# A table of projected node rows kept as three bf16 parts instead of one fp32 row, in a graph convolution on one core

## The edit

`h_table` gets rows of 3 x 256 bf16 numbers (1536 bytes, 1024 before). Each pair of tiles is cut in four steps: ScalarE writes bf16(h * dinv) (`cut`), VectorE writes the fp32 remainder `left` (`over`), ScalarE copies the remainder to bf16 (`cut_again`), and VectorE (11 pairs) or GpSimd (14 pairs) subtracts once more and writes the last part (`rest`). The norms and scales of the last 13 tiles come a turn earlier, the index columns are interleaved with the pairs, and the stores are in nine buffers. In `gather_stage` each product of one fp32 matmul becomes three bf16 matmuls into the same PSUM bank, `hot` is bf16 with another layout, and `msg` has four buffers (GpSimd still runs at most four groups ahead).

```diff
-        self.h_table = dram("h_table", [ROWS, D])
+        self.h_table = dram("h_table", [ROWS, 3 * D], BF16)
...
+                    def rest(j):                                   # GpSimd
+                        w = tiles_of(turns[j])
+                        pool.wait_ge(second_ready, j + 1)
+                        nc.gpsimd.tensor_tensor(third[j % NB][:, 0:w, last_third], left[j % NR][:, 0:w, :], third[j % NB][:, 0:w, second], ALU.subtract).then_inc(pool_third, 1)
...
-                    def scale(i, n=2):                             # ScalarE
-                        c = (i - NE) % NS
-                        act.wait_ge(h_done, i + 1)
-                        after(act, hs_out[c], 16 * ((i - NE) // NS))
-                        for k in range(n):
-                            nc.scalar.activation(hs[c][:, k, :], h_ps[i % NH][:, k, :], ACT.Copy, scale=self.dinv[:, 2 * i + k:2 * i + k + 1]).then_inc(hs_ready, 1)
+                    def cut(j):
+                        ...
+                        after(act, third_out[j % NB], 16 * (j // NB))
+                        for k in range(tiles_of(i)):
+                            last = nc.scalar.activation(third[j % NB][:, k, first], (raw[i] if i < LATE else h_ps[i % NH])[:, k, :], ACT.Copy, scale=self.dinv[:, 2 * i + k:2 * i + k + 1])
+                        last.then_inc(first_ready, 1)
+                    def cut_again(j):
+                        w = tiles_of(turns[j])
+                        act.wait_ge(left_ready, j + 1)
+                        nc.scalar.copy(third[j % NB][:, 0:w, second], left[j % NR][:, 0:w, :]).then_inc(second_ready, 1)
...
-                            last = nc.vector.tensor_scalar(raw[i][:, k, :], (raw[i] if i < LATE else h_ps[i % NH])[:, k, :],
-                                                           self.dinv[:, 2 * i + k:2 * i + k + 1], None, ALU.mult)
-                        last.then_inc(raw_ready, 1)
+                    def over(j):                                   # VectorE
+                        i = turns[j]
+                        dve.wait_ge(first_ready, j + 1)
+                        if j >= NR:
+                            whole(dve, j - NR)
+                        for k in range(tiles_of(i)):
+                            last = nc.vector.scalar_tensor_tensor(left[j % NR][:, k, :], (raw[i] if i < LATE else h_ps[i % NH])[:, k, :],
+                                                                  self.dinv[:, 2 * i + k:2 * i + k + 1], third[j % NB][:, k, first], ALU.mult, ALU.subtract)
+                        last.then_inc(left_ready, 1)
...
-            hot = [s.sb(f"hot{i}", [P, GE, P]) for i in range(NH // 2)]
+            hot = [s.sb(f"hot{i}", [P, P, GE], BF16) for i in range(OWN)]
...
-                        nc.vector.tensor_tensor(hot[b % NH][:, :, :], self.dst_lo[:, ds(GE * g, GE)].unsqueeze(2).broadcast_to([P, GE, P]),
-                                                self.iota[:, :].unsqueeze(1).broadcast_to([P, GE, P]), ALU.is_equal).then_inc(hot_ready, 1)
+                        nc.vector.tensor_tensor(hot[b % NH][:, :, :], self.dst_lo[:, ds(GE * g, GE)].unsqueeze(1).broadcast_to([P, P, GE]),
+                                                self.iota_8[:, :, 0:GE], ALU.is_equal).then_inc(hot_ready, 1)
...
-                            last = nc.tensor.matmul(acc[b % NA][:, :], hot[b % NH][:, c, :], msg[b][:, c, :], start=(c == 0), stop=(c == n - 1))
+                            for i in range(3):
+                                last = nc.tensor.matmul(acc[b % NA][:, :], hot[b % NH][:, :, c], msg[b % NM][:, c, i * D:(i + 1) * D],
+                                                        start=(c == 0 and i == 0), stop=(c == n - 1 and i == 2))
```

More of the change, by code:

```diff
@@ L350, in front_stage @@
         NH = 4
-        NS = 4
+        NR = 4
+        NB = 9
         PAIRS = T // 2
@@ L355, in front_stage @@
         LATE = NE - NH
-        early = list(range(LATE, NE)) + list(range(LATE))
+        turns = list(range(LATE, NE)) + [i for m in range(LATE) for i in (NE + m, m)] + list(range(NE + LATE, PAIRS + 1))
+        by_pool = lambda j: turns[j] < NE
+        so_far = lambda j, pool: sum(by_pool(m) == pool for m in range(j + 1))
+        tiles_of = lambda i: min(2, T - 2 * i)
         XC = 7
@@ L383, in front_stage @@
             hi_hot = [piece(HIGH * HE // 2).bitcast(BF16).rearrange("p (c n k) -> p c n k", c=HE // 2, k=2) for _ in range(2)]
-            hs = [piece(2 * D).rearrange("p (k d) -> p k d", d=D) for _ in range(NS)]
-            raw = [piece(2 * D).rearrange("p (k d) -> p k d", d=D) for _ in range(NE)]
+            left = [hot.rearrange("p c n k -> p (c n k)").bitcast(F32)[:, 0:2 * D].rearrange("p (k d) -> p k d", d=D) for hot in lo_hot + hi_hot]
+            raw = [piece(2 * D).rearrange("p (k d) -> p k d", d=D) for _ in range(LATE)]
             xn = [piece(D) for _ in range(2)]
+            third = [piece(3 * D).bitcast(BF16).rearrange("p (k d) -> p k d", d=3 * D) for _ in range(5)]
+            third += [s.sb(f"third{i}", [P, 2, 3 * D], BF16) for i in range(NB - len(third))]
+            first, second, last_third = slice(0, D), slice(D, 2 * D), slice(2 * D, 3 * D)
             deg1 = s.sb("deg1", [P, T])
@@ L400, in front_stage, with whole @@
             names = """consts_in edges_in rows_in src_in x_in w_in zero_ready zeroed cols reach_ready reach_out reach_in hot_ready hot_used
-                deg_chain spread_ready halves_ready deg_done inv_ready stats_ready var_ready sd_ready rstd_ready shift_ready xn_ready turned_ready xt_kept h_done raw_kept raw_ready hs_ready"""
+                deg_chain spread_ready halves_ready deg_done inv_ready stats_ready var_ready sd_ready rstd_ready shift_ready xn_ready turned_ready xt_kept h_done raw_kept first_ready left_ready second_ready pool_third dve_third"""
             (consts_in, edges_in, rows_in, src_in, x_in, w_in, zero_ready, zeroed, cols, reach_ready, reach_out, reach_in, hot_ready, hot_used,
              deg_chain, spread_ready, halves_ready, deg_done, inv_ready, stats_ready, var_ready, sd_ready, rstd_ready, shift_ready, xn_ready, turned_ready, xt_kept, h_done,
-             raw_kept, raw_ready, hs_ready) = [s.sem(n) for n in names.split()]
-            hs_out = s.sems("hs_out", NS)
-            raw_out = s.sem("raw_out")
+             raw_kept, first_ready, left_ready, second_ready, pool_third, dve_third) = [s.sem(n) for n in names.split()]
+            third_out = s.sems("third_out", NB)
+            def whole(eng, j):
+                eng.wait_ge(pool_third if by_pool(j) else dve_third, so_far(j, by_pool(j)))
             with nc.Block() as block:
@@ L430, in _ @@
                             n += 1
[L432 to L437, removed]
-                        c = (i - NE) % NS
[L439 to L452, removed]
+                    for j, i in enumerate(turns):
+                        w = tiles_of(i)
+                        whole(sp, j)
+                        sp.dma_start(self.h_table[2 * P * i:2 * P * i + w * P, :].rearrange("(k p) d -> p k d", p=P), third[j % NB][:, 0:w, :]).then_inc(third_out[j % NB], 16)
+                    for b in range(NB):
+                        sp.wait_ge(third_out[b], 16 * ((PAIRS + 1 - b + NB - 1) // NB))
                     sp.wait_ge(zeroed, 16 * n)
@@ L475, in _, with both @@
                     paired(pool, lambda i, p, h: scales(i, p), NX)
-                    paired(pool, lambda i, p, h: scales(NX + i, p), AHEAD)
+                    def rest(j):
+                        w = tiles_of(turns[j])
+                        pool.wait_ge(second_ready, j + 1)
+                        nc.gpsimd.tensor_tensor(third[j % NB][:, 0:w, last_third], left[j % NR][:, 0:w, :], third[j % NB][:, 0:w, second], ALU.subtract).then_inc(pool_third, 1)
+                    def both(i):
+                        scales(NX + 2 * i, 0)
+                        scales(NX + 2 * i + 1, 1)
+                    both(0)
+                    both(1)
+                    rest(0)
+                    rest(1)
+                    both(2)
+                    rest(2)
+                    rest(3)
+                    both(3)
+                    rest(5)
+                    both(4)
                     pool.wait_ge(reach_ready, 2)
@@ L480, in _ @@
                         nc.gpsimd.dma_start(self.bounds[k].rearrange("(p c) one -> p (c one)", p=GP), reach[:, k, :]).then_inc(reach_out, 16)
+                    rest(7)
+                    both(5)
+                    rest(9)
+                    scales(T - 1, 0)
                     pool.wait_ge(reach_out, 32)
@@ L483, in _ @@
                         nc.gpsimd.dma_start(self.reach[:, k, :], self.bounds[k].rearrange("g one -> one g").partition_broadcast(P).rearrange("p a g -> p (a g)")).then_inc(reach_in, 16)
+                    for j in range(NH + LATE // 2 + 2, PAIRS + 1):
+                        if by_pool(j):
+                            rest(j)
                 @block.scalar
```

(147 more changed lines are left out.)

## What the kernel has to compute

```python
xn = layernorm(x)
h = xn @ W                                     # 6250 x 256
deg_inv_sqrt = where(deg > 0, rsqrt(max(deg, 1)), 0.0)
norm = deg_inv_sqrt[src] * deg_inv_sqrt[dst]
out = segment_sum(h[src] * norm[:, None], dst)
...                                            # attention, mixture of experts, a second layer
```

## The kernel as it stood

| what | value |
|---|---|
| time of the profiled execution / its span | 2610.39 us / 2608.6 us |
| `dinv` written (L613) | at 105.35 us |
| last scaling of h in `front_stage` ends (L505) | at 133.97 us |
| first / last indirect DMA of the convolution starts (L945) | at 138.1 us / at 1152.5 us |
| last addition into X in the stage ends (L1037) | at 1157.96 us |
| first work of the next stage on VectorE (L1534) | at 1160.26 us |
| busy in 600 to 800 us, of 200 us: TensorE, VectorE, ScalarE, GpSimd | 166.12, 100.61, 42.09, 152.55 us |
| DMA share in the same stretch, bytes moved | 0.35, 102 GB/s |

### Its profile

The page is one execution under the profiler, slowest core; times in us unless marked ns, Lnnn a source line. Parts: engine busy times, 40 slices in busy tenths (PEclk is TensorE's granted clock), DMA queues, the critical chain, the costliest instruction groups (busy, mean ns, idle before and its releaser), DMA issues. The chain is left out here.

```text
span 2608.6 us, 47040 instructions
## 1 busy us (share of the span) xinstructions
PE 2213.6 (85%) x12461; PEld 1822.5 (70%) x12462; DVE 1457.3 (56%) x4032; ACT 827.7 (32%) x2317; POOL 1612.0 (62%) x2089
## 2 busy tenths in 40 slices
PE   7967777788887765668899999899989999995998
PEld 5745566565655544458699999677668888884898
DVE  9865544444555544448422222399978777787111
ACT  2512222222222111125233333256534334431333
POOL 4767777777777777750365555377756666660333
PEclk9988988887789878865999999899989999996999
DMA  5233333333333333342233333132211111111121
GB/s 166 86 111 101 100 101 101 99 103 101 102 102 101 102 100 103 101 123 90 80 108 108 124 124 123 59 116 87 89 57 43 44 46 42 42 42 59 35 36 29
DMA packets 139022, 227.27 MB, mean 87 GB/s; under 512 B 26923, under 2 KB 99456, under 8 KB 138946
## 3 DMA queue, kind: packets, MB, share of 16 engines
q0 software_dynamic: 56240, 142.70, 19.6%
q1 hardware_dynamic: 81186, 82.10, 9.5%
q10 hardware_dynamic: 1520, 1.58, 0.2%
HBM read 174.97 MB, written 51.30 MB: 87 GB/s over the span
## 5 line engine op out<-in xcount | busy, mean ns | idle before, releaser
L945 POOL DMA_INDIRECT all_XN<-h_table,l_srcI x782 | 777.5, 994 | 243.6 <-issue 229.1
L1152 PE MATMUL gcn_acc<-all_XN,gcn_hot 128*128 128x256 f32 x796 | 251.3, 471 | 128.1 <-DMA all_XN<-h_table,l_srcI 107.7
L1152 PE MATMUL gcn_acc<-all_XN 128*128 128x256 f32 x768 | 242.8, 471 | 126.7 <-DMA all_XN<-h_table,l_srcI 106.3
L1152 PEld LDWEIGHTS gcn_acc<-all_XN,gcn_hot 128*128 128x128 f32 x796 | 176.2, 232 | 186.6 <-issue 108.2
L1152 PEld LDWEIGHTS gcn_acc<-all_XN 128*128 128x128 f32 x768 | 168.2, 229 | 182.2 <-issue 95.0
L1848 ACT ACTIVATE moe_hidden<-moe_hid_ps,moe_b 128x128 f32<-128x128 f32 x420 | 131.2, 363 | 281.9 <-PE moe_hid_ps L1929 281.9
L1045 DVE COPY_PREDICATED gcn_last_seen<-gcn_seen_sb,gcn_seen 128x392 f32<-128x392 int32 x98 | 57.7, 589 | 280.5 <-ACT gcn_seen_sb L879 280.4
L1929 PEld LDWEIGHTS moe_hid_ps<-moe_xst,held_held 128*128 128x128 f32 x1680 | 204.3, 193 | 12.0 <-issue 7.4
L1929 PE MATMUL moe_hid_ps<-moe_xst,held_held 128*128 128x128 f32 x1680 | 207.7, 277 | 2.0 <-DVE moe_xst L1869 2.0
L879 ACT COPY gcn_seen_sb<-gcn_seen 128x392 f32<-128x392 f32 x98 | 47.5, 485 | 501.9 <-PE gcn_seen L1159 500.6
L1936 PE MATMUL moe_y_ps<-held_held,moe_hidden 128*128 128x256 f32 x840 | 198.8, 379 | 0.1
(11 more groups left out here) (433 smaller groups left out, 4649.3 us busy)
## 6 DMA issues: line engine op xcount, KB each, us to landing
held_held<-in_e_w SPq DMA_DIRECT2D x32, 512.0 KB
slots_out<-moe_y SPq DMA_DIRECT2D x105, 128.0 KB
all_XN<-h_table,l_srcI POOLq DMA_INDIRECT x782, 2.7
all_X<-in_x SPq DMA_DIRECT2D x7, 896.0 KB, 11.0
rows_table<-all_XN SPq DMA_DIRECT2D x7, 896.0 KB, 4.2
z_table<-held_held SPq DMA_DIRECT2D x49, 128.0 KB
x_table<-all_XN SPq DMA_DIRECT2D x49, 128.0 KB, 1.7
out<-all_X SPq DMA_DIRECT2D x49, 128.0 KB, 1.7
```

The lines of the kernel that those rows point to most:

```text
L945: nc.gpsimd.indirect_dma_start(msg[b][:, c, :], None, self.h_table, bass.IndirectOffsetOnAxis(self.srcI[:, GE * g + c:GE * g + c + 1], 0)) ...
L1152: last = nc.tensor.matmul(acc[b % NA][:, :], hot[b % NH][:, c, :], msg[b][:, c, :], start=(c == 0), stop=(c == n - 1))
```

## Expected

The prediction took GpSimd's gathers to bound the convolution and ScalarE's work the first stage's tail. It summed 2610.3 + 23 (longer tail) - 5 (shorter compare) = 2628 us, with a range of 2606 to 2650.

## Timing with the edit

About level: a run takes 0.32% more time than it did.

The changed kernel took 2616.22 us (median of 9 runs, 2613.39 to 2621.27) against 2608.49 us before (9 runs, 2604.84 to 2610.91): ratio 1.0032, 95% interval 1.0022 to 1.0043. It is slower by 7.7 us. The profiled execution took 2615.57 us, its span is 2613.8 us.

A forecast was written before the change was run, and what follows sets the result against it.

The forecast's parts named there:

- The convolution goes at GpSimd's pace, not TensorE's: Convolution: 782 indirect DMAs of 994 ns plus 229.1 us of issue time set the pace; bf16 matmuls only lengthen TensorE's waits.
- A row grown by half costs GpSimd nothing: Convolution gathers: same GpSimd time per gather despite longer rows; DMA share grows from 0.35 to about 0.5, no limit.
- 5 us back from a shorter compare: Convolution: the bf16 one-hot takes VectorE about half as long, which returns an estimated 5 us.
- 38 us that GpSimd loses above its median: Convolution: 994 against 946 ns per gather, times 782, about 38 us, falling together with VectorE's work.
- The tail grows by 23 us: First stage after `dinv`: cutting all 25 pairs lengthens the tail by about 23 us, so the first gather starts later.
- ScalarE as the tail's limit, with 51.5 us of work: First stage's tail: ScalarE's normalizations, copies and scalings total 51.5 us, where the tail took about 29 us before.
- The sum: Whole kernel: 23 us more in the tail less 5 us back in the convolution, from 2610.3 to 2628 us.

## Afterwards

### Why the prediction was right in its direction and too high in its size

The main cause of the measured 7.7 us is the tail of the first stage: all rows of h are cut into three parts after `dinv` is known, and the first indirect DMA starts 21.9 us later. About half of that (12.3 us) comes back in the convolution, because the bf16 compare on VectorE, which builds the one-hot matrix of targets, holds up GpSimd's gathers (its indirect DMAs) less.

- **The convolution goes at GpSimd's pace, not TensorE's: right.** With three bf16 matmuls for one fp32 matmul TensorE waits longer for rows (259.5 us against 214.1), and the median gather stays at 949 ns (946 before). When only the compare was made slow again, with the bf16 matmuls kept, the stretch of gathers took 1021.6 us, longer than the 1014.4 of the kernel before: nothing of the 12.3 us is left for the matmuls.
- **A row grown by half costs GpSimd nothing: right.** The median gather moved by 3 ns, the DMA share rose from 0.35 to 0.54, and landing from 2.7 to 3.0 us.
- **5 us back from a shorter compare: the step that failed.** The mechanism was right, the size was not. The prediction named 38 us that GpSimd loses above its median, said that they fall together with VectorE's work, and expected the compare to take half as long, yet took only 5 us for it without a sum. The trace before had the price: the compare held up 82 gathers for 26.6 us in all. After the change, 39% shorter (422 against 688 ns), it held up 66 gathers for 10.7 us. Of these 15.9 us back, 5.4 went to the other one-hot compare, which held up as many gathers as before but for longer. All in all GpSimd's gathers lost 25.2 us instead of 37.7, 12.5 less, and the stretch was 12.3 us shorter.
- **The tail grows by 23 us: measured 21.9, in part by luck.** With the cuts left out and the same bytes stored, the first gather came at 145.2 us and the kernel took 2604.30 us, 0.9979 of the kernel before. Cutting is thus 14.8 of the 21.9; the other 7.1 came with the larger stores, which run at 399 GB/s at that run's end, and with the new order around them; no run separates these two. The prediction had no term for the stores.
- **ScalarE as the tail's limit, with 51.5 us of work: wrong in the change.** The single durations on ScalarE do add up to about 51 us, but its instructions overlap: from 105 to 160 us it is busy for 42.3 us, VectorE for 46.9, where the prediction had about 45. Only with the third part's subtractions left out is ScalarE busy without a gap from 115 to 145 us, and the first gather then comes at 153.8 us. In the change itself VectorE is the limit: two remainders from SBUF take 1.58 us beside a subtraction of GpSimd, and 0.88 without it.
- **The sum.** Predicted were +23 - 5 = +18. In the profiled executions the start of the next stage moved by +21.9 - 12.3 - 1.1 = +8.5 us (the end of the stage got 1.1 us shorter); the medians moved by 7.7. Of the difference 7.3 us is the compare. The time fell into the range, near its lower end.

The Trainium skill, page "SBUF — State Buffer", section "Who interferes with whom", says that a VectorE instruction with two SBUF inputs contends with a GpSimd instruction that reads SBUF, and that one with at most one SBUF input outside the two-port modes does not. The traces agree on both sides. In the kernel before, 165 times a gather began while such an instruction with two SBUF inputs still had 0.17 us or more to run, and 151 times it took more than 960 ns; beside additions and copies with one input in PSUM this happened in none of 95 cases. In the tail remainders read from SBUF take up to 1.37 us beside GpSimd, those from PSUM at most 0.48.

### What to carry to other kernels

Where GpSimd's gathers set the pace, sort their durations by what VectorE is running when each begins: the excess over the median belongs to particular instructions. A shorter instruction catches fewer gathers and holds each for less time, so here one that was 39% shorter cost 60% less (10.7 us for 26.6); but others may hold gathers for longer in their turn, as the second compare did. A new pass over data that must wait for a late number moves the start of the next stage, by whichever engine has the most of it; so count the busy time of each engine between the two points, not the sum of its single durations, and the bytes of the stores as well. A gain on an engine that already waits (here TensorE) gave nothing.

### What the runs showed of the hardware that was not expected

- TensorE's busy time on the sums fell only by a fifth: 494.1 us for 782 fp32 products before (251.3 + 242.8, two records of 471 ns each) and 400.8 us for 2346 bf16 matmuls after (304.1 + 96.7). Its granted clock also fell, from a mean of 0.83 to one of 0.67 in the stretch 1000 to 1120 us, that is, it spent more time at 1.2 and less at 2.4 GHz; TensorE was busy for 60.9 us of that stretch, against 71.3 before. The stretch of gathers got shorter all the same.
- A gather alone takes 946 ns. One that begins while VectorE has 0.17 us or more of an instruction with both inputs in SBUF still to run was lengthened 151 of 165 times in the kernel before; over all traces such gathers end 0.78 to 0.84 us behind that instruction's end. One that has begun first was almost always left alone: in the kernel before, a compare that began inside a gather lengthened it twice, by 1.7 us in all.
- The compare with a bf16 result and an fp32 operand (684 ns, as long as the old one) cost GpSimd more than the old fp32 compare, 31.3 us against 26.6: it held up 91 gathers instead of 82, and each for 344 ns instead of 324. Why they met more often stays open.
- Zeroing nine buffers on GpSimd at the start, long before its first scales, moved `dinv` by 8.6 us; the first copy behind the zeroing took 7.11 us instead of 0.45. What it waited for was not tried.
